# First attention of a two-layer block: chunk order across head quads, paired narrow maxima tiles, and score masks moved from TensorE to GpSimd

### What does this kernel compute?

```python
def _L0_attn_ref(x, Wq, bq, Wk, bk, Wv, bv, Wo, bo):
    ...
    Qg = Q.reshape(Bx, Tx, N_KV_HEADS, N_GROUPS, D_HEAD)
    scale = jnp.sqrt(jnp.float32(D_HEAD))
    scores = jnp.einsum('bqkgd,bskd->bkgqs', Qg, K) / scale
    causal = jnp.triu(jnp.ones((Tx, Tx), bool), k=1)
    scores = jnp.where(causal, -jnp.inf, scores)
    attn = jax.nn.softmax(scores, axis=-1)
    out = jnp.einsum('bkgqs,bskd->bqkgd', attn, V).reshape(Bx, Tx, C)
    return out @ Wo + bo
...
x = x + 0.5 * _L0_ffn_ref(_layernorm(x, axis=-1), ...)
x = x + _L0_attn_ref(_layernorm(x, axis=-1), ...)
x = x + 0.5 * _L0_ffn_ref(_layernorm(x, axis=-1), ...)
x = x + 0.5 * _L1_ffn_ref(_layernorm(x, axis=-1), ...)
x = x + _L1_attn_ref(_layernorm(x, axis=-1), ...)
x = x + 0.5 * _L1_ffn_ref(_layernorm(x, axis=-1), ...)
return x
```

### Which lines change?

It has three parts, all in the first attention.

- Order: quad 0 goes through its chunks in rising order, and then the other three quads go together, chunk 3 of each, then chunk 2, 1 and 0.
- Maxima tiles: where the last piece of a query tile's keys is 128 or 256 columns wide, two heads that share the rows of the array (0 and 2, 1 and 3) lie side by side in one bank, and one reduction gives both maxima. Wider pieces stay one head to a tile. TensorE does the same matmuls for them.
- Score masks: the two mask matmuls of each head of a diagonal unit go. Instead GpSimd sets the entries of the block of 128 x 128 above the diagonal to zero after the exponential, for four heads in one instruction, and the weighted sum of a diagonal unit waits for that (`cut`). The maxima tiles keep their mask matmuls.

```diff
+SLOT0 = CHUNK
+
+
+def max_pieces(j, qt):
+
+    length = (qt + 1) * P
+    rest = length % SLOT0
+    heads = min(2, SLOT0 // rest) if rest else 0
+    return [(j, qt, h, 1, k0, SLOT0) for k0 in range(0, length - rest, SLOT0) for h in range(QUAD)] \
+        + [(j, qt, h, heads, length - rest, rest) for h in range(QUAD if heads == 1 else heads)]
+
+
 class Attn0Plan:

-    chunks = [(g, c) for g in range(QUADS) for c in (range(CHUNKS) if g + 1 < QUADS else range(CHUNKS)[::-1])]
+    chunks = [(0, c) for c in range(CHUNKS)] + [(g, c) for c in range(CHUNKS)[::-1] for g in range(1, QUADS)]
     units = [(j, kt) for j, (g, c) in enumerate(chunks) for kt in range(CT * c + CT)]
-    tiles = [(j, CT * c + t, kc, h) for j, (g, c) in enumerate(chunks) for t in range(CT) for kc in range(c + 1)
-             for h in range(QUAD)]
+    SLOT, SLOTS = SLOT0, 3
+
+    tiles = [piece for j, (g, c) in enumerate(chunks) for t in range(CT) for piece in max_pieces(j, CT * c + t)]
+    MOST = -(-T // SLOT)
     LAG = 2
     RING = 4
-    BANKS = 3
     BEHIND = 4
     AHEAD = 4
     starts = [u for u, (j, kt) in enumerate(units) if kt == 0]
-    ends = [n + 1 for n, (j, qt, kc, h) in enumerate(tiles) if (qt % CT, kc, h) == (CT - 1, qt // CT, QUAD - 1)]
+    ends = [n + 1 for n, (one, after) in enumerate(zip(tiles, tiles[1:] + [(len(tiles),)])) if after[0] > one[0]]
...
+    @classmethod
+    def diagonal(cls, u):
+        j, kt = cls.units[u]
+        return kt >= CT * cls.chunks[j][1]
+
+    @classmethod
+    def diagonals_to(cls, u):
+        return sum(cls.diagonal(v) for v in range(u + 1))
...
+            for u, (j, kt) in enumerate(plan.units):
+                if plan.diagonal(u):
+                    off = (kt - CT * plan.chunks[j][1]) * P
+                    pool.wait_ge(exped, 2 + u * 2 + 2)
+                    block_of = prob[:, u % plan.RING, :, off:off + P]
+                    pool.affine_select(out=block_of, in_=block_of, compare_op=ALU.is_ge, fill=0.0, base=0,
+                                       pattern=[[0, QUAD], [1, P]], channel_multiplier=-1).then_inc(cut, 1)
...
-                dve.tensor_reduce(part[:, qt, h, kc:kc + 1], ring_ps[:, i % BANKS, 0:w], AX.X, ALU.max) \
+                dve.tensor_reduce(part[:, qt, h:h + 2 * heads - 1:2, k0 // SLOT],
+                                  slot_of(i)[:, 0:heads * w].rearrange("p (h w) -> p h w", h=heads), AX.X, ALU.max) \
...
             def max_tile(n):
-                j, qt, kc, h = plan.tiles[n]
+                j, qt, h0, heads, k0, w = plan.tiles[n]
                 g = plan.chunks[j][0]
-                w = min(CHUNK, (qt + 1) * P - kc * CHUNK)
-                diagonal = kc == qt // CT
-                rows = slice(h % 2 * HALF, h % 2 * HALF + MAX0)
-                out = ring_ps[:, ring["tile", n] % BANKS, :]
+                i = ring["tile", n]
+                diagonal = k0 + w == (qt + 1) * P
                 if n == LATE:
                     pe.wait_ge(spread[1], 16 * 4 * len(PAIRS0))
-                pe.wait_ge(ring_used, ring["tile", n] + 1)
-                ins = pe.matmul(out[:, 0:w], qs[rows, 2 * g + h // 2, qt * P:(qt + 1) * P],
-                                ks[rows, g // 2, kc * CHUNK:kc * CHUNK + w], start=True, stop=not diagonal)
-                if diagonal:
-                    ins = masked(out[:, w - P:w], h % 2, MASK_QK)
+                pe.wait_ge(ring_used, i + 1)
+                for e in range(heads):
+                    h = h0 + 2 * e
+                    rows = slice(h % 2 * HALF, h % 2 * HALF + MAX0)
+                    first = i % SLOTS * SLOT + e * w
+                    ins = pe.matmul(ring_ps[:, first:first + w], qs[rows, 2 * g + h // 2, qt * P:(qt + 1) * P],
+                                    ks[rows, g // 2, k0:k0 + w], start=True, stop=not diagonal)
+                    if diagonal:
+                        ins = masked(ring_ps[:, first + w - P:first + w], h % 2, MASK_QK)
                 ins.then_inc(ring_done, 1)
...
                 pe.wait_ge(exped, u * 2 + pair + 1)
-                diagonal = kt >= CT * c
                 for h in range(2):
                     rows = slice(h * HALF, h * HALF + MAX0 + 1)
                     ins = pe.matmul(score_ps[:, pair, h, off:CHUNK], ks[rows, g // 2, kt * P:(kt + 1) * P],
                                     qs[rows, 2 * g + pair, c * CHUNK + off:(c + 1) * CHUNK], start=True,
-                                    stop=not diagonal)
-                if diagonal:
-                    for h in range(2):
-                        ins = masked(score_ps[:, pair, h, off:off + P], h, MASK_KQ)
+                                    stop=True)
                 ins.then_inc(scored, 1)

             def weigh(u):
@@ -947,6 +978,8 @@
                 g, c = plan.chunks[j]
                 off = max(0, kt - CT * c) * P
                 pe.wait_ge(exped, 2 + u * 2 + 2)
+                if plan.diagonal(u):
+                    pe.wait_ge(cut, plan.diagonals_to(u))
```

More of the change, by code:

```diff
@@ L753, in attn0 @@
     ring = plan.ring()
-    UNITS, BANKS = len(plan.units), plan.BANKS
-    LATE = next(n for n, (j, qt, kc, h) in enumerate(plan.tiles) if qt >= TILES // 2)
+    UNITS, SLOT, SLOTS = len(plan.units), plan.SLOT, plan.SLOTS
+    LATE = next(n for n, (j, qt, h, heads, k0, w) in enumerate(plan.tiles) if qt >= TILES // 2)
     IDENT, MASK_QK, MASK_KQ = range(3)
@@ L758, in attn0 @@
         m = Core(nc, stack, "attn0_")
-        part = m.sb("part", [P, TILES, QUAD, CHUNKS])
+        part = m.sb("part", [P, TILES, QUAD, plan.MOST])
         mx = m.sb("mx", [P, P])
@@ L765, in attn0 @@
         score_ps = m.ps("score_ps", [P, 2, 2, CHUNK])
-        ring_ps = m.ps("ring_ps", [P, BANKS, CHUNK])
+        ring_ps = m.ps("ring_ps", [P, SLOTS * SLOT])
         o_ps = m.ps("o_ps", [P, CHUNK])
@@ L774, in attn0 @@
         exped = m.sem("exped")
+        cut = m.sem("cut")
         weighed = m.sem("weighed")
@@ L778, in attn0, with slot_of @@
         block = stack.enter_context(nc.Block())
+        def slot_of(i):
+            return ring_ps[:, i % SLOTS * SLOT:(i % SLOTS + 1) * SLOT]
         @block.gpsimd
@@ L789, in _ @@
             for j, (g, c) in enumerate(plan.chunks):
-                sp.wait_ge(ring_used, BANKS + ring["rows", j] + 1)
+                sp.wait_ge(ring_used, SLOTS + ring["rows", j] + 1)
                 for h in range(QUAD):
@@ L799, in _ @@
         def _(dve):
-            dve.sem_inc(ring_used, BANKS)
+            dve.sem_inc(ring_used, SLOTS)
             dve.wait_ge(part_blank, 2)
             def reduce_max(n):
-                j, qt, kc, h = plan.tiles[n]
+                j, qt, h, heads, k0, w = plan.tiles[n]
                 c = plan.chunks[j][1]
-                w = min(CHUNK, (qt + 1) * P - kc * CHUNK)
                 i = ring["tile", n]
@@ L820, in reduce_max @@
                         dve.wait_ge(ring_done, ring["rows", j - 1] + 1)
-                    dve.wait_ge(ring_used, BANKS + i + 1)
+                    dve.wait_ge(ring_used, SLOTS + i + 1)
                     dve.tensor_reduce(mx[:, 0:QUAD * CT].rearrange("p (h t) -> p t h", t=CT),
-                                      part[:, CT * c:CT * c + CT, :, 0:c + 1], AX.X, ALU.max, negate=True) \
+                                      part[:, CT * c:CT * c + CT, :, 0:-(-(c + 1) * CHUNK // SLOT)], AX.X, ALU.max, negate=True) \
                        .then_inc(mx_ready, 1)
@@ L829, in keep_rows @@
                     dve.wait_ge(row_set, 16 * QUAD * j)
-                dve.tensor_copy(mxT[:, :], ring_ps[0:QUAD * CT, ring["rows", j] % BANKS, 0:P]).then_inc(ring_used, 1)
+                dve.tensor_copy(mxT[:, :], slot_of(ring["rows", j])[0:QUAD * CT, 0:P]).then_inc(ring_used, 1)
             def put_out(j):
@@ L834, in put_out @@
                 if j > 0:
-                    dve.wait_ge(ring_used, BANKS + ring["out", j - 1] + 1)
+                    dve.wait_ge(ring_used, SLOTS + ring["out", j - 1] + 1)
                 dve.wait_ge(ring_done, ring["out", j] + 1)
-                o = ring_ps[:, ring["out", j] % BANKS, :].rearrange("p (t h w) -> p t h w", t=CT, h=QUAD)
+                o = slot_of(ring["out", j])[:, 0:CHUNK].rearrange("p (t h w) -> p t h w", t=CT, h=QUAD)
                 dve.reciprocal(inv[:, :, :], o[:, :, :, D0:D0 + 1].rearrange("p t h o -> p t (h o)")) \
@@ L914, in turn_rows @@
                 pe.wait_ge(ring_used, ring["rows", j] + 1)
-                pe.transpose(ring_ps[:, ring["rows", j] % BANKS, 0:P], mx[:, :], k.ident[:, :]).then_inc(ring_done, 1)
+                pe.transpose(slot_of(ring["rows", j])[:, 0:P], mx[:, :], k.ident[:, :]).then_inc(ring_done, 1)
             def turn_o(j):
@@ L921, in turn_o @@
                 for t in range(CT):
-                    ins = pe.transpose(ring_ps[:, ring["out", j] % BANKS, t * P:(t + 1) * P],
+                    ins = pe.transpose(slot_of(ring["out", j])[:, t * P:(t + 1) * P],
                                        oT[:, t * P:(t + 1) * P], k.ident[:, :])
```

### What did one profiled run look like?

The page is one execution under the profiler, slowest core; times in us unless marked ns, Lnnn a source line. Parts: engine busy times, 40 slices in busy tenths (PEclk is TensorE's granted clock), DMA queues, the critical chain, the costliest instruction groups (busy, mean ns, idle before and its releaser), DMA issues. The chain is left out here.

```text
span 2293.0 us, 45394 instructions
## 1 busy us (share of the span) xinstructions
PE 2001.3 (87%) x17344; PEld 1240.1 (54%) x17344; DVE 1703.0 (74%) x3584; ACT 1142.3 (50%) x1674; POOL 913.2 (40%) x790
## 2 busy tenths in 40 slices
PE   4669999998469979982899999999999999899898
PEld 3323333334445544440566666666666666688565
DVE  6569989984775668882888888888888887443665
ACT  1315666686325323330466666666666666532332
POOL 0000000000204426661577777777777777500122
PEclk8659999999769989995999999999999999999799
DMA  1240000000220014444323333234222232132000
GB/s 49 49 66 1 2 1 2 1 2 8 69 92 1 1 24 138 138 139 103 74 66 66 56 84 66 57 57 93 57 57 57 57 61 47 64 135 110 1 19 19
DMA packets 164988, 125.45 MB, mean 55 GB/s; under 512 B 61612, under 2 KB 147004, under 8 KB 159936
## 3 DMA queue, kind: packets, MB, share of 16 engines
q1 hardware_dynamic: 164800, 122.89, 21.8%
HBM read 76.06 MB, written 46.53 MB: 53 GB/s over the span
## 5 line engine op out<-in xcount | busy, mean ns | idle before, releaser
L1637 POOL TENSOR_TENSOR attn_low<-attn_prob,attn_high 128x1024 f16<-128x1024 f32 (+2 forms) x448 | 604.3, 1368 | 231.9 <-ACT attn_prob L1730 230.8
L1730 ACT ACTIVATE attn_high<-attn_shift 128x1024 f16<-128x1024 f32 (+2 forms) x448 | 320.8, 716 | 364.4 <-DVE attn_shift L1697 329.7
L1777 PE MATMUL attn_o_ps<-attn_v,attn_high 128*128 128x129 f16 x2176 | 388.6, 219 | 33.3 <-DVE attn_att L1675 25.5
L816 DVE TENSOR_REDUCE attn_part<-attn_ring_ps 128x1 f32<-128x512 f32 (+3 forms) x640 | 348.7, 602 | 65.0 <-PE attn_ring_ps L891 53.2
L1778 PE MATMUL attn_o_ps<-attn_v,attn_high 128*128 128x128 f16 x2176 | 388.7, 221 | 0.0
L1779 PE MATMUL attn_o_ps<-attn_v,attn_low 128*128 128x129 f16 x2176 | 387.8, 218 | 0.0
L1661 DVE TENSOR_REDUCE attn_part<-attn_max_ps 128x1 f32<-128x512 f32 x384 | 262.3, 685 | 115.7 <-PE attn_max_ps L1742 115.7
L878 ACT ACTIVATE attn_prob<-attn_score_ps 128x1024 f32<-128x1024 f32 (+3 forms) x320 | 269.5, 897 | 122.8 <-PE attn_score_ps L936 67.3
L1697 DVE TENSOR_TENSOR attn_shift<-attn_score_ps,attn_row 128x1024 f32<-128x1024 f32 (+3 forms) x384 | 308.5, 817 | 21.0 <-PE attn_score_ps L1758 19.8
L1730 ACT ACTIVATE attn_prob<-attn_shift 128x1024 f32<-128x1024 f32 (+2 forms) x448 | 315.9, 705 | 0.0
L1777 PEld LDWEIGHTS attn_o_ps<-attn_v,attn_high 128*128 128x128 f16 x2176 | 209.7, 96 | 77.7 <-issue 47.3
(11 more groups left out here) (214 smaller groups left out, 3310.2 us busy)
## 6 DMA issues: line engine op xcount, KB each, us to landing
qk_scr<-qkv_qk SPq DMA_DIRECT2D x80, 256.0 KB, 2.8
attn_row<-row_scr SPq DMA_DIRECT2D x64, 256.0 KB, 4.3
att_scr<-attn_att SPq DMA_DIRECT2D x64, 256.0 KB, 4.9
wo_att<-att_scr SPq DMA_DIRECT2D x16, 1024.0 KB, 4.8
attn_q<-qk_scr SPq DMA_DIRECT2D x15, 1024.0 KB, 9.3
v_scr<-qkv_v SPq DMA_DIRECT2D x16, 256.0 KB, 3.2
attn_v<-v_scr SPq DMA_DIRECT2D x8, 512.0 KB, 11.3
a_qs<-q_scr SPq DMA_DIRECT2D x12, 256.0 KB, 9.2
```

What stands on the lines that cost most here:

```text
L816: dve.tensor_reduce(part[:, qt, h, kc:kc + 1], ring_ps[:, i % BANKS, 0:w], AX.X, ALU.max) \
L1637: ins = pool.tensor_tensor(low[:, u % plan.RING, s, off:CHUNK], prob[:, u % 2, s, off:CHUNK], high[:, u % plan.RING, s, off:CHUNK], ALU.su ...
L1730: ins = act.activation(out, shift[:, u % 2, s, off:CHUNK], ACT.Exp, scale=SCALE)
L1777: pe.matmul(o_ps[:, t, 0:VO], ph, vh, start=start, stop=False, skip_group_check=True)
```

### How fast was the old version?

| | us |
|---|---|
| time, median of 3 runs | 2299.29 (2298.33 to 2299.76) |
| profiled execution, its own time | 2294.79 |
| its span in the trace | 2293.0 |
| PE busy (share of the span) | 2001.3 (87%) |
| DVE busy | 1703.0 (74%) |
| ACT busy | 1142.3 (50%) |
| POOL busy | 913.2 (40%) |
| L878, exponentials of the first attention: first and last start | 157.4 and 555.1 |

### What was predicted before the run?

VectorE and TensorE were taken to share the first attention's bound, TensorE pacing after 490 us. VectorE's 329 us at 92 to 93% busy plus 18 us gave 373 instead of 403, 28 us less: 2271 us, 2252 to 2293.

### Did it help?

Run time went down by 0.92%.

The changed kernel takes 2278.59 us (median of 8 runs, 2273.01 to 2286.97) against 2298.93 us (median of 8) before: a ratio of 0.9908, 95% interval 0.9894 to 0.9923, about 21 us less by that ratio. (The ratios here are those on record with their intervals; they differ a little from the quotient of two medians, and "us less" is worked out from the ratio.) The forecast was 2271 us, 28 less. The profiled execution has a span of 2277.0 us. In it the exponentials of the first attention start at 155.9 us and the last of them at 536.9, against 157.4 and 555.1 before, so the 16 us by which the two spans differ lie in this stage. They are fewer than 21 because the profiled execution of the kernel before, 2294.79 us, was quicker than each of its eight timed runs.

A forecast was written before the change was run, and what follows sets the result against it.

The forecast's parts named there:

- 9.7 us from 64 fewer reductions on VectorE: First attention, VectorE: pairing narrow diagonal tiles removes 64 of 640 reductions, 151 to 153 ns per pair, 9.7 us.
- 50 us of masks as work of TensorE: First attention, TensorE: score masks of 64 diagonal units, 512 small matmuls, go; up to 50 us, much off VectorE's path.
- The cost of GpSimd's fills: 64 fills of 128x512 between exponential and weighted sum, about 1 us each, covered by two units of lag.
- the strongest way to a slower kernel: Fills cost 68 us against 50 us of masks, 2 us exposed in 24 late diagonal units: about 2317 us; slower 0.10.
- The order: Large chunks before small ones in three quads spread maxima towards the end, filling VectorE's slack after 490 us.
- The sum: First attention: VectorE's 329 us at 92 to 93% busy, 355 us, plus about 18 us: 373 instead of 403.

### Why was the prediction right, and where its reasons were not?

The forecast was 28 us less, 2252 to 2293 us; the kernel took about 21 less, 2278.59 us. Direction and range were right, and pairing was among the causes named; but the reason given for pairing and the idle time in the sum were not right, so that the number came out near is in part luck. In what follows a sum "at the full clock" compares two traces over the same units of work (one tile of 128 keys of one quad and chunk, 159 in all), without those in which, or in the one before which, TensorE's granted clock was at half.

- **Main cause: paired narrow tiles, through the ring of PSUM banks.** With the paired tiles alone the kernel took 2293.52 us against 2310.52, a ratio of 0.9934, where the whole change has 0.9908. With three banks and one narrow tile in each, the ring holds little work: TensorE must wait for a bank between small tiles, then goes to its weighted sum, and VectorE runs dry. That the gain is in the bank and its handshake was tested from two sides. With the 64 reductions put back on paired tiles the kernel was still 0.41% faster than before (0.9959), and VectorE's idle time ahead of the maxima reductions was 29.8 us against 40.1 before. With one-head tiles in the paired tiles' schedule it was 0.46% slower (1.0046), with 46.9 us; at the full clock 139 units took 8.21 us longer than with the paired tiles in two reductions. The two also differ in the order of the heads (0, 2, 1, 3 against 0, 1, 2, 3), which was not tried by itself. The mean granted clock went along: 0.9299 with pairs alone against 0.9270 before, 0.9241 with one-head tiles in the new schedule against 0.9279. So the ratios hold some of the clock's effect, and the units alone put the pairs at 5.67 us in 145 units. By that measure the fills gave as much (6.2 us in 142, beside the other two parts); the pairs are the main cause by the time, of which the fills alone took nothing off (1.0004).
- **Step that failed: 9.7 us from 64 fewer reductions on VectorE.** The forecast found the right part and took the wrong mechanism. It added up mean durations (2 x 284 ns against 417), but reductions in a queue overlap, and a reduction saved while VectorE would wait for TensorE saves nothing. With the 64 put back on paired tiles VectorE was busy for 334.3 us of the attention instead of 331.1 and waited for maxima tiles for 29.8 us instead of 35.4; at the full clock they cost 0.5 us over 148 units, though the ratios (0.9959 against 0.9934, on two chips) leave room for a few us.
- **Step that failed: 50 us of masks as work of TensorE, "much of it off VectorE's path".** The 50 us stood beside the sum and not in it, and were weighed in full only against the cost of the fills. The caution was right and the size was not: moving the masks alone gave 3.4 us over 135 units at the full clock, and nothing in the time (1.0004), while the mean granted clock went from 0.9270 to 0.9243. In the changed kernel's eight runs the time falls by 1.7 us for each 0.001 of clock (a straight line through them; the ends are 2286.97 us at 0.924 and 2273.01 at 0.931); 0.0027 would cost 4.6 us, an estimate from that, which is about what the fills gave. The clock is lower in each kernel with the fills than in its counterpart without them: 0.9268 in the old order with pairs against 0.9299 with pairs alone, and 0.9285 in the whole change against 0.9310 without the fills (these two not taken side by side). But one-head tiles in the new schedule, without a fill, have 0.9241 against 0.9279, so it is not shown that moving the masks is what lowers it. Beside paired tiles and the new order the fills gave 6.2 us over 142 units, and the ratio went from 0.9919 to 0.9908, which their intervals do not tell apart.
- **The cost of GpSimd's fills: right.** The forecast was about 1 us each, covered by the two units of lag; a fill took 0.64 us, and TensorE waited for one of 64, for 0.3 us. So the strongest way to a slower kernel, 2 us exposed in each diagonal unit of the short chunks at the end, did not come about.
- **The order: too much expected of it.** It was to fill VectorE's slack at the end. Alone it made no difference that could be told (0.9998); with the paired tiles in place it gave 3.55 us over 148 units, and 0.9919 for both. The slack stayed: from VectorE's last maxima reduction to the end of the last exponential lie 14.8 us after the change and 14.1 before.
- **The sum.** It took VectorE as the limit: 329 us of work at a busy share of 92 to 93%, 355 us, and 18 us behind it, 373 in place of 403. Up to the last maxima reduction, first before and then after the change, VectorE (the third engine) did this:

```profile
157.00:541.40 384.40, 368.11 (x3354) 137.04 (x3355) 337.04 (x647) 264.59 (x319) 0.00 (x0) 0.98 0.01 1
157.00:522.40 365.40, 351.26 (x2915) 119.65 (x2917) 329.19 (x587) 262.66 (x317) 35.68 (x56) 0.98 0.01 1
```

The work came out as forecast, 329.2 us. The share rose from 87.7% to 90.1% and not to 92 or 93%, so the stretch is 365.4 us and not 355. With the 14.8 us behind it the stage ends 380.2 us after 157; before, that was 398.5, since the 403 ran on to 560 us, past the last exponential at 555.5. So 18.3 us went in the traces, 7.2 of them VectorE's work and the rest its idle time, which the forecast put at 20 of its 30 us. The work did not fall by the saved reductions alone: with the paired tiles and all 640 reductions it had already gone from 338.2 to 334.3 us, as more of them ran in a queue. At the full clock the parts add up to pairs -5.7, order -3.6 and fills -6.2, 15.4 us in all, against 15.0 for the whole change over about as many units.

### What carries over to other kernels?

A ring of banks is as deep as the work that its banks hold: where tiles of very different widths share it, pack the narrow ones to a full bank and hand them over once, before counting instructions saved on the reader: here VectorE waited for 29.8 us in place of 40.1 with the same number of reductions. The pair here joins heads that use the same rows of the array; the Trainium skill, TensorEngine Tiling (Array Packing), "Gotcha 1: PSUM Pressure", says that different row tiles cannot access one PSUM bank at the same time, and in the traces here the matmuls of the two heads of a pair follow one another (0.18 us apart); no run put heads of different rows into one bank. A saving on an engine that is always busy by the profile can be worth nothing: compare the same units in two traces at the same clock before believing it, and look at the mean clock of all runs for what was taken back.

### What did the runs show of the hardware that was not expected?

Reductions in a queue overlap: one of 128x512 takes 683 ns on average, but four in a row in the changed kernel's timeline took 2.48 us, 0.62 each.

```profile
302.71 2.48 DVE L848 TENSOR_REDUCE attn_part<-attn_ring_ps 128x1 f32<-128x512 f32 x4
```

The Trainium skill, VectorE: DVE Perf Modes, "The DRAIN you can't avoid", has the next operation start when the pipeline is empty, and adds that one which is not held starts earlier; the trace agrees with the latter.

GpSimd's fill of 128x512 fp32 values took 0.64 us, 2.2 times that of 128x128 (0.29 us) for four times the values.

TensorE's granted clock differed between kernels that do the same sums: 0.9243 with the masks moved to GpSimd and 0.9270 before, 0.9313 with paired tiles in two reductions and 0.9278 before, 0.9241 with one-head tiles in the paired tiles' schedule and 0.9279 before; what makes the difference was not shown. Between 176 and 240 us TensorE was busy by the profile for 59.85 us of 64 with the fills and 58.80 without, and yet granted 0.81 and 0.97 of full speed; it had made 395 and 516 matmuls.
